# An order-2 Hyena block beside a gated FFN on one core: two projected blocks per FFN product, the second v bank rounded earlier, and output-weight work and last-step DVE work in another order

## The chip, the core and the metric

The kernel runs on one core of a Trainium2 chip. The engines are TensorE (PE, with its weight loads shown apart as PEld), VectorE (DVE), ScalarE (ACT), GpSimd (POOL) and SyncE (SP, which only issues DMAs here). Each engine runs its own list of instructions strictly in order, and the lists meet at semaphores. The metric is device time in microseconds (us), lower is better.

## What is computed

The input is `x`, 1 x 4096 tokens x 256 channels. With `xn` the layer norm of `x`:

```python
x = x + attn(xn) + ffn(xn)

# attn: a second layer norm (gamma, beta), then
proj = layernorm(xn) @ W_in + b_in            # 256 -> 3 x 256: v, x1, x2
y = v
for kern, xi in ((k0, x1), (k1, x2)):
    y = causal_conv(y, kern) * xi             # per channel, 128 taps along the tokens
attn = xn + (y @ W_out + b_out)

# ffn: int32 weights, scaled by 1/127
h = silu(xn @ w_gate.T) * (xn @ w_up.T)       # 256 -> 768
ffn = h @ w_down.T                            # 768 -> 256
```

Results are in float32. The kernel splits each float32 operand into a rounded float16 half and a float16 rest and multiplies the halves, so most operands exist twice.

## The kernel before, in words

There are 32 token blocks of 128 tokens. A **first stage** (up to about 95 us in the trace) normalises, transposes and projects x1. The **main stage** is a loop over 16 groups `G` of 16 channels (L476 to L493 on PE). A **last stage** scales, transposes and projects the gated result y with W_out, 32 blocks.

In group `G` PE does three pieces: the first convolution of the 16 channels beside FFN step 3G (`convolve_beside`, L414), the projection of 16 token blocks for the *next pair* of groups beside FFN step 3G+1 (`project_beside`, L420), and the second convolution beside FFN step 3G+2. A convolution channel is 4 small matmuls against a banded matrix that SP loads from DRAM (`bands`). An FFN step `n` is 4 gate products, 4 up products (512 columns each) and 8 down products (256 columns each) that belong to step n-2 (`ffn_part`, L369). The projections of a group fill two PSUM banks (`bank_p`), 8 blocks in each; "first bank" and "second bank" below are `banks_of(G)` and `banks_of(G) + 1`. Groups 14 and 15 project nothing. Each pair of groups (even, odd) consumes the v and x2 that the pair before it projected. Folds of finished FFN chunks into `res` happen in even groups.

The chain that v takes from the projection to the convolution: `scale_bank` on DVE (L721), `add_bias` on POOL (L999), `round_v` on ACT (L579), `split_v` on POOL (L1005); the first convolution of an even group waits for the last `split_v`.

The chain of a convolution result: `copy_lo` on ACT (L621) copies one half of a `bank_c` bank, `add_halves` on DVE (L851) adds the other half and so frees the bank, `gate_1` or `gate_2` on POOL (L1062, L1068) multiplies with x1 or x2, and between the two convolutions `round_y1` (ACT, L627) and `split_y1` (DVE, L855) make the halves for the second. PE may not write a `bank_c` bank again before `add_halves` of two half-groups earlier is done (L446 to L448): the first convolution of group G+1 waits for `add_halves(G, 1, 0)`. The chain of an FFN step: `silu` (ACT, L607), `hidden` (DVE, L830), `round_h` (ACT, L613), `split_h` (DVE, L835).

The order of the DVE, ACT and POOL work of a group is written out by hand: DVE at L893 to L922, ACT at L631 to L648, POOL at L1071 to L1085. On DVE a group is: `token_max` of the group before (L860), `add_halves(G,0,0)`, `hidden`, `split_h`, `add_halves(G,0,1)`, `split_y1`, `scale_bank` of the first bank, `hidden`, `split_h`, in even groups a fold (L842), `scale_bank` of the second bank, in group 12 `output_weights` (L863), `add_halves(G,1,0)`, `hidden`, `split_h`, `add_halves(G,1,1)`.

## Time and profile before

| | us |
|---|---|
| median of 3 runs | 374.84 |
| lowest and highest | 373.56 and 377.35 |
| profiled execution | 376.25 |
| its span, first to last instruction | 374.4 |
| mean granted TensorE clock | 0.945 of full speed |

| engine | busy us | share |
|---|---|---|
| PE | 314.0 | 84% |
| PEld | 244.9 | 65% |
| DVE | 253.6 | 68% |
| ACT | 183.2 | 49% |
| POOL | 196.6 | 53% |

The profiled execution is 1.4 us above the median. In a timeline row the columns are start, duration, engine, line, operation, output and inputs with their shapes, how many instructions the row merges, and in brackets the idle time of the engine before it with what ended that. A matmul's duration runs past the start of the next one, since matmuls are pipelined: the distance between starts is what one costs. Distances between starts are used below for DVE and ACT too, where an instruction with no wait starts a little before the one ahead of it ends.

### The profile page before, as it was taken

The page shows a single profiled execution, that of the slowest core. Times are in us where ns is not written, and L with a number is a line of the kernel's source. Part 1 is how long each engine was busy: PE and PEld are TensorE (multiplying, and loading weights), DVE is VectorE, ACT ScalarE, POOL GpSimd, SP SyncE. Part 2 cuts the span into 40 slices and gives each one's busy share as a digit, 9 for nine tenths or more (in the row PEclk, how much of TensorE's full clock was granted, in tenths as well). Part 3 has the DMA queues.
Part 4 walks back from the last instruction along what each step waited for, and adds up shares of the span by engine and source line. Part 5 has one row for each costly group of instructions (what it writes and reads, how often), then busy time and mean ns, then how long its engine had stood idle before and what let it go on. Part 6 is the DMA issues. An engine that isn't in the chain of part 4 may idle for free.

```text
span 374.4 us, 11762 instructions
## 1 busy us (share of the span) xinstructions
PE 314.0 (84%) x4940; PEld 244.9 (65%) x4940; DVE 253.6 (68%) x522; ACT 183.2 (49%) x383; POOL 196.6 (53%) x268
## 2 busy tenths in 40 slices
PE   0637593988699889999999999999997997857995
PEld 0426462877477667677777777777765775645994
DVE  1894994788356766666667657667658666576986
ACT  1465363896253434433534444434443344427993
POOL 3697085466566746747657667567564573210000
PEclk9977867899899999999999999999999899996999
DMA  8996100033268758687786786886886768500345
GB/s 251 340 306 218 65 1 4 2 92 137 56 242 374 249 218 320 256 321 279 268 355 237 283 355 227 306 333 222 315 315 247 268 202 339 199 0 3 115 168 170
DMA packets 22072, 81.00 MB, mean 216 GB/s; under 512 B 2050, under 2 KB 13186, under 8 KB 13826
## 3 DMA queue, kind: packets, MB, share of 16 engines
q1 hardware_dynamic: 21026, 79.04, 57.7%
q10 hardware_dynamic: 992, 1.18, 1.0%
q8 instruction: 41, 0.67, 0.7%
q14 instruction: 13, 0.11, 0.1%
HBM read 75.50 MB, written 4.72 MB: 214 GB/s over the span
## 4 chain that ended last, share of the span: by engine, by line
DVE 28%; ACT 18%; POOL 17%; PE 17%; issue 15%; DMA 3%; POOLq 0%; DVEq 0%; SPq 0%; ACTq 0%
PE bank_c L270 6%; DVE sgh L830 6%; ACT hhl L613 5%; DVE vx L721 4%; POOL vx L999 3%; PE bank_g L270 3%; PE bank_u L270 3%; ACT vx L663 3%; POOL x1y L1068 3%; DMA res<-in_L_attn_x 3%; DVE ybuf L851 3%; POOL ybuf L1062 3%; DVE hhl L835 2%; DVE res L842 2%; POOL vhl L1005 2%
## 5 line engine op out<-in xcount | busy, mean ns | idle before, releaser
L270 PE MATMUL bank_d<-wd,hhl 128*128 128x256 f16 x384 | 87.3, 271 | 4.5 <-DVE hhl L835 4.1
L270 PEld LDWEIGHTS bank_p<-wq,xT 128*128 128x128 f16 x1536 | 72.4, 99 | 18.2 <-issue 2.2
L270 PE MATMUL bank_p<-wq,xT 128*128 128x64 f16 x1536 | 82.2, 195 | 1.8 <-issue 1.8
L270 PEld LDWEIGHTS bank_c<-vhl,bands 128*128 128x128 f16 x1024 | 52.7, 98 | 28.5 <-issue 13.4
L270 PE MATMUL bank_c<-vhl,bands 128*128 128x64 f16 (+3 forms) x1024 | 61.4, 187 | 10.2 <-POOL vhl L1005 7.9
L270 PE MATMUL bank_u<-xT,wgu 128*128 128x512 f16 x192 | 66.7, 381 | 0.0
L270 PE MATMUL bank_g<-xT,wgu 128*128 128x512 f16 x192 | 66.7, 381 | 0.0
L270 PEld LDWEIGHTS bank_c<-ybuf,bands 128*128 128x128 f16 x1024 | 51.7, 96 | 19.2 <-issue 3.2
L270 PE MATMUL bank_c<-ybuf,bands 128*128 128x64 f16 (+3 forms) x1024 | 60.1, 184 | 2.7 <-DVE ybuf L855 2.7
L835 DVE TENSOR_TENSOR hhl<-sgh,hhl 128x512 f16<-128x512 f32 x48 | 39.0, 812 | 34.1 <-ACT hhl L613 34.1
L613 ACT CAST hhl<-sgh 128x512 f16<-128x512 f32 x48 | 29.6, 617 | 54.9 <-DVE sgh L830 54.6
L999 POOL TENSOR_TENSOR vx<-vx,bias 128x512 f32<-128x512 f32 x32 | 34.4, 1074 | 41.7 <-DVE vx L721 40.9
L607 ACT ACTIVATE sgh<-bank_g,cst 128x512 f32<-128x512 f32 x48 | 32.7, 681 | 25.7 <-PE bank_g L270 25.6
L270 PEld LDWEIGHTS bank_d<-wd,hhl 128*128 128x128 f16 x384 | 37.0, 97 | 5.9 <-ACT hhl L613 4.4
L270 PE MATMUL bank_c<-wq,xr 128*128 128x256 f16 x192 | 31.3, 308 | 8.3 <-DVE x1y L713 4.5
L1068 POOL TENSOR_TENSOR x1y<-ybuf,vx 128x256 f32<-128x256 f32 x32 | 27.3, 867 | 19.6 <-DVE ybuf L851 19.6
L830 DVE SCALAR_TENSOR_TENSOR sgh<-bank_u,cst,sgh 128x512 f32<-128x512 f32 x48 | 35.6, 742 | 0.0
L851 DVE TENSOR_TENSOR ybuf<-bank_c,xr 128x256 f32<-128x256 f32 x64 | 26.6, 416 | 13.0 <-ACT xr L621 12.5
L1062 POOL TENSOR_TENSOR ybuf<-ybuf,x1y 128x256 f32<-128x256 f32 x32 | 23.3, 728 | 21.2 <-DVE ybuf L851 21.2
L1005 POOL TENSOR_TENSOR vhl<-vx,vhl 128x256 f16<-128x256 f32 x32 | 24.3, 758 | 15.1 <-ACT vhl L579 15.1
L621 ACT COPY xr<-bank_c 128x256 f32<-128x256 f32 x64 | 23.6, 369 | 16.9 <-PE bank_c L270 16.9
L270 PEld LDWEIGHTS bank_c<-wq,xr 128*128 128x128 f16 x192 | 20.5, 111 | 13.6 <-issue 5.3
(167 smaller groups left out, 541.6 us busy)
## 6 DMA issues: line engine op xcount, KB each, us to landing
bands<-taps_seq SPq DMA_DIRECT2D x64, 1024.0 KB, 7.6
out<-res SPq DMA_DIRECT2D x8, 512.0 KB, 2.9
res<-in_L_attn_x SPq DMA_DIRECT2D x3, 1024.0 KB, 10.4
res<-in_L_attn_x SPq DMA_DIRECT2D x2, 512.0 KB, 8.3
bands<-in_L_attn_W_in ACTq DMA_DIRECT2D x1, 768.0 KB, 5.7
bands<-in_L_ffn_w_gate SPq DMA_DIRECT2D x1, 768.0 KB, 10.0
bands<-in_L_ffn_w_up SPq DMA_DIRECT2D x1, 768.0 KB, 10.2
vx<-in_L_ffn_w_down SPq DMA_DIRECT2D x1, 768.0 KB, 10.5
```

The costliest lines, as they stand in the source:

```text
L270: return nc.tensor.matmul(o, w, m, start=start, stop=stop, skip_group_check=True)
L607: nc.scalar.activation(sgh[:, n % 2, :], bank_g[:, :], ACT.Silu, scale=c(C_GS)).then_inc(sg_ready, 1)
L613: nc.scalar.copy(hhl[:, n % 3, 0, :], sgh[:, n % 2, :]).then_inc(hh_ready, 1)
L621: nc.scalar.copy(conv_lo[:, h, :, :], o[:, 1, :, :]).then_inc(lo_copied, 1)
L721: nc.vector.tensor_tensor(vx[:, r % 2, :, :, blocks].rearrange("p i c b -> p (i c) b"), bank_p[n % 2][:, :].rearrange("p (b c) -> p c b", ...
L830: nc.vector.scalar_tensor_tensor(out=sgh[:, n % 2, :], in0=bank_u[:, :], scalar=c(C_HS), in1=sgh[:, n % 2, :], op0=ALU.mult, op1=ALU.mult) ...
L835: nc.vector.tensor_tensor(hhl[:, n % 3, 1, :], sgh[:, n % 2, :], hhl[:, n % 3, 0, :], ALU.subtract).then_inc(hl_ready, 1)
L851: nc.vector.tensor_tensor(y1f[:, h * CH:(h + 1) * CH, :], o[:, 0, :, :], conv_lo[:, h, :, :], ALU.add).then_inc(c_added, 1)
L999: nc.gpsimd.tensor_tensor(tile, tile, off, ALU.add).then_inc(vx_ready, 1)
L1005: nc.gpsimd.tensor_tensor(vhl[:, r % 2, 1, :, blocks], vx[:, r % 2, 0, :, blocks], vhl[:, r % 2, 0, :, blocks], ALU.subtract).then_inc(vl_ ...
L1062: nc.gpsimd.tensor_tensor(y1f[:, chans, :], y1f[:, chans, :], x1y2[:, G * CG + h * CH:G * CG + (h + 1) * CH, :], ALU.mult).then_inc(y1_rea ...
L1068: nc.gpsimd.tensor_tensor(x1y2[:, G * CG + h * CH:G * CG + (h + 1) * CH, :], y1f[:, h * CH:(h + 1) * CH, :], vx[:, r % 2, 1, g * CG + h * ...
```

## The change

Four edits. (1) In `project_beside` two projected blocks stand ahead of each of the 8 gate and up products, and the 8 down products follow alone. (2) On ACT, `round_v` of the second bank stands ahead of `copy_lo(G, 1, 0)`, not behind it. (3) `output_weights` is cut in three: the channel scales in group 8, the scaled weights in group 10, their maximum in group 12. (4) Behind the loop on DVE, the maximum over the first 15 groups is taken while DVE waits for POOL, `hidden(47)` goes ahead of `token_max(15)`, and the scales of y (`st`) are made before `split_h(47)`. The semaphore `ymax_ready` goes.

```diff
--- before.py
+++ after.py
...
@@ -420,12 +420,12 @@
             def project_beside(banks, n, general):
 
                 for i in range(16):
-                    if banks is not None:
-                        m = banks + i // PB
-                        if i % PB == 0:
+                    for j in (2 * i, 2 * i + 1) if banks is not None and i < 8 else ():
+                        m = banks + j // PB
+                        if j % PB == 0:
                             pe.wait_ge(proj_ev, m - 1)
-                        last = project(m, PB * (m % NPB) + i % PB)
-                        if i % PB == PB - 1:
+                        last = project(m, PB * (m % NPB) + j % PB)
+                        if j % PB == PB - 1:
                             last.then_inc(proj_mm, 1)
                     ffn_part(n, i, general)
 
@@ -640,9 +640,9 @@
                     round_v(banks_of(G))
                 if G < NG - 1:
                     silu(SG * G + 2)
-                copy_lo(G, 1, 0)
                 if banks_of(G) is not None:
                     round_v(banks_of(G) + 1)
+                copy_lo(G, 1, 0)
                 if G < NG - 1:
                     round_h(SG * G + 2)
                 copy_lo(G, 1, 1)
@@ -857,10 +857,10 @@
 
             def token_max(G):
                 dve.wait_ge(y2_ready, 2 * (G + 1))
-                nc.vector.tensor_reduce(ymax[:, G, :], x1y2[:, G * CG:(G + 1) * CG, :].rearrange("p c b -> p b c"),
-                                        AX.X, ALU.max, apply_absolute_value=True).then_inc(ymax_ready, 1)
-
-            def output_weights():
+                return nc.vector.tensor_reduce(ymax[:, G, :], x1y2[:, G * CG:(G + 1) * CG, :].rearrange("p c b -> p b c"),
+                                               AX.X, ALU.max, apply_absolute_value=True)
+
+            def output_scales():
 
                 link(nc.vector.tensor_tensor(qch[:, :], sdg[:, 0:2], sdg[:, 2:4], ALU.mult))
                 link(nc.vector.tensor_scalar(qch[:, :], qch[:, :], Y1_SCALE, None, ALU.mult))
@@ -868,10 +868,14 @@
                 link(nc.vector.tensor_tensor(qch[:, :], qch[:, :], kmax[:, 1, :, 0], ALU.mult))
                 link(nc.vector.tensor_tensor(qch[:, :], qch[:, :], kmax[:, 1, :, 1], ALU.mult))
                 link(nc.vector.reciprocal(qch[:, :], qch[:, :]))
+
+            def output_weights():
                 dve.wait_ge(wout_loaded, 16)
                 for k in range(KD):
                     last = nc.vector.tensor_scalar(wout[:, k, :], wout[:, k, :], col(qch, k), None, ALU.mult)
                 link(last)
+
+            def output_maxima():
                 nc.vector.tensor_reduce(pmw[:, 0:1], wout[:, :, :].rearrange("p k n -> p (k n)"), AX.X, ALU.max,
                                         apply_absolute_value=True).then_inc(wo_max, 1)
 
@@ -910,8 +914,12 @@
                     fold(G // 2 - 1)
                 if banks_of(G) is not None:
                     scale_bank(banks_of(G) + 1)
+                if G == NG - 8:
+                    output_scales()
+                if G == NG - 6:
+                    output_weights()
                 if G == NG - 4:
-                    output_weights()
+                    output_maxima()
                 if G == NG - 1:
                     split_output_weights()
 
@@ -920,16 +928,17 @@
                     hidden(SG * G + 2)
                     split_h(SG * G + 2)
                 add_halves(G, 1, 1)
-            token_max(NG - 1)
+
+            earlier = stats[:, :, :].rearrange("p n s -> p (n s)")[:, 0:NB]
+            link(nc.vector.tensor_reduce(earlier, ymax[:, 0:NG - 1, :].rearrange("p g b -> p b g"), AX.X, ALU.max))
             hidden(STEPS - 1)
-            split_h(STEPS - 1)
-
-
-            dve.wait_ge(ymax_ready, NG)
+            link(token_max(NG - 1))
             dve.wait_ge(bout_added, NB)
-            link(nc.vector.tensor_reduce(st[:, 2, :], ymax[:, :, :].rearrange("p g b -> p b g"), AX.X, ALU.max))
+            link(nc.vector.tensor_tensor(st[:, 2, :], earlier, ymax[:, NG - 1, :], ALU.max))
             link(power_of_two(st[:, 0, :], st[:, 2, :], TOP))
             nc.vector.tensor_scalar(st[:, 1, :], st[:, 0, :], c(C_OS), None, ALU.mult).then_inc(st_ready, 1)
+            split_h(STEPS - 1)
+
             dve.wait_ge(st_ready, 1)
             link(nc.vector.reciprocal(st[:, 1, :], st[:, 1, :]))
```

ACT in the steady state, one group from its first `round_v` (L579) on. `vhl<-vx` is `round_v`, `sgh<-bank_g` is `silu`, `xr<-bank_c` is `copy_lo`, `hhl<-sgh` is `round_h`. Before:

```order
L579 CAST vhl<-vx 128x32x8 [waits vx_ready]
L607 ACTIVATE sgh<-bank_g,cst 128x512 [waits hl_ready,gate_mm]
L621 COPY xr<-bank_c 128x256 [waits c_added,conv_mm1]
L579 CAST vhl<-vx 128x32x8 [waits vx_ready]
L613 CAST hhl<-sgh 128x512 [waits down_mm,h_ready]
L621 COPY xr<-bank_c 128x256 [waits c_added,conv_mm1]
```

The same place in the changed kernel:

```order
L607 ACTIVATE sgh<-bank_g,cst 128x512 [waits hl_ready,gate_mm]
L579 CAST vhl<-vx 128x32x8 [waits vx_ready]
L621 COPY xr<-bank_c 128x256 [waits c_added,conv_mm1]
L613 CAST hhl<-sgh 128x512 [waits down_mm,h_ready]
L621 COPY xr<-bank_c 128x256 [waits c_added,conv_mm1]
```

The second `round_v` and the first copy of `bank_c` have changed places; the copy is now queued behind a wait for `vx_ready`, the semaphore of POOL's `add_bias`.

PE in the same group, the projections. `bank_p<-wq,xT` are projection matmuls (6 for a block), `bank_g` and `bank_u` the gate and up products, `bank_d` the down products. Before, around the middle of the piece:

```order
L270 MATMUL bank_p<-wq,xT 128x64 x6
L270 MATMUL bank_u<-xT,wgu 128x512
L270 MATMUL bank_p<-wq,xT 128x64 x6
L270 MATMUL bank_d<-wd,hhl 128x256
L270 MATMUL bank_p<-wq,xT 128x64 x6
```

The end of the piece now:

```order
L270 MATMUL bank_p<-wq,xT 128x64 x12
L270 MATMUL bank_u<-xT,wgu 128x512
L270 MATMUL bank_p<-wq,xT 128x64 x12
L270 MATMUL bank_u<-xT,wgu 128x512
L270 MATMUL bank_d<-wd,hhl 128x256 x8
```

The same instructions are there; both banks are full before the first down product, and the last up product stands behind all 16 blocks, where it stood behind 8.

DVE behind the last `add_halves` (`ybuf<-bank_c,xr`). Before:

```order
L851 TENSOR_TENSOR ybuf<-bank_c,xr 128x256 [waits lo_copied] x2
L860 TENSOR_REDUCE ymax<-x1y 128x32 [waits y2_ready]
L830 SCALAR_TENSOR_TENSOR sgh<-bank_u,cst,sgh 128x512 [waits up_mm,sg_ready]
L835 TENSOR_TENSOR hhl<-sgh,hhl 128x512 [waits hh_ready]
L930 TENSOR_REDUCE lns<-ymax 128x32 [waits bout_added,ymax_ready]
```

And now (the four instructions of `power_of_two` and the scale L939 are unchanged between the two):

```order
L851 TENSOR_TENSOR ybuf<-bank_c,xr 128x256 [waits lo_copied] x2
L933 TENSOR_REDUCE stats<-ymax 128x32
L830 SCALAR_TENSOR_TENSOR sgh<-bank_u,cst,sgh 128x512 [waits up_mm,sg_ready,dve_chain]
L860 TENSOR_REDUCE ymax<-x1y 128x32 [waits y2_ready]
L937 TENSOR_TENSOR lns<-stats,ymax 128x32 [waits bout_added,dve_chain]
```

The long reduction over `ymax` stands ahead of the wait for POOL, a short maximum takes its place, and `split_h` (L835) has gone behind the scales.

## Rows read from the trace of the kernel before

**Rows 1.** Who waited for whom, PE: us in total, times, longest us.

```profile
PE bank_c L270 <- POOL vhl L1005: 7.9, 7, 3.7
```

**Rows 2.** Stretches: start and end, length, busy us by engine, clock, DMA share, GB/s.

```profile
214.22:243.26 29.04, 28.31 (x544) 21.82 (x545) 18.91 (x31) 12.58 (x26) 18.92 (x25) 1.00 0.78 294
290.00:295.00 5.00, 5.00 (x73) 3.36 (x71) 3.15 (x5) 1.84 (x5) 3.68 (x6) 0.70 0.65 239
```

**Rows 3.** Timeline of PE: group 0's projections, then group 8.

```profile
104.51 1.56 PE L270 MATMUL bank_p<-wq,xT 128*128 128x64 f16 x48
...
214.22 0.26 PE L270 MATMUL bank_c<-vhl,bands 128*128 128x64 f16 x4 [0.74 <-POOL vhl L1005]
...
218.55 0.34 PE L270 MATMUL bank_p<-wq,xT 128*128 128x64 f16 x6
...
223.95 0.26 PE L270 MATMUL bank_c<-ybuf,bands 128*128 128x64 f16 x4
...
228.29 0.26 PE L270 MATMUL bank_c<-vhl,bands 128*128 128x64 f16 x4
```

**Rows 4.** Timeline of DVE, groups 8 and 9.

```profile
224.80 1.40 DVE L842 SCALAR_TENSOR_TENSOR res<-bank_d,cst,res 128x512 f32<-128x512 f32 x2
226.12 0.68 DVE L721 TENSOR_TENSOR vx<-bank_p,lns 128x512 f32<-128x512 f32 x1
226.92 0.42 DVE L851 TENSOR_TENSOR ybuf<-bank_c,xr 128x256 f32<-128x256 f32 x1
...
236.73 0.69 DVE L855 SCALAR_TENSOR_TENSOR ybuf<-ybuf 128x512 f16<-128x512 f32 x1 [1.50 <-ACT ybuf L627]
...
239.98 0.68 DVE L721 TENSOR_TENSOR vx<-bank_p,lns 128x512 f32<-128x512 f32 x1
```

**Rows 5.** Timeline of ACT, the end of group 8.

```profile
226.52 0.37 ACT L621 COPY xr<-bank_c 128x256 f32<-128x256 f32 x1 [0.39 <-PE bank_c L270]
227.98 0.40 ACT L579 CAST vhl<-vx 128x256 f16<-128x256 f32 x1 [1.09 <-POOL vx L999]
228.29 0.61 ACT L613 CAST hhl<-sgh 128x512 f16<-128x512 f32 x1
```

**Rows 6.** Timeline of POOL: `add_bias` of the second bank in groups 0 and 9.

```profile
108.62 1.07 POOL L999 TENSOR_TENSOR vx<-vx,bias 128x512 f32<-128x512 f32 x1 [0.15 <-DVE vx L721]
...
240.74 1.08 POOL L999 TENSOR_TENSOR vx<-vx,bias 128x512 f32<-128x512 f32 x1
```

**Rows 7.** Timelines of PE and DVE where groups 13, 14 begin.

```profile
288.86 0.26 PE L270 MATMUL bank_c<-vhl,bands 128*128 128x64 f16 x4 [2.32 <-DVE ybuf L851]
...
313.54 0.26 PE L270 MATMUL bank_c<-ybuf,bands 128*128 128x64 f16 x4 [1.62 <-DVE ybuf L855]
...
303.21 0.42 DVE L851 TENSOR_TENSOR ybuf<-bank_c,xr 128x256 f32<-128x256 f32 x1 [1.58 <-ACT xr L621]
...
312.59 0.69 DVE L855 SCALAR_TENSOR_TENSOR ybuf<-ybuf 128x512 f16<-128x512 f32 x1 [1.50 <-ACT ybuf L627]
```

**Rows 8.** `split_h(3G)` on DVE in groups 8 and 9, and POOL beside it.

```profile
218.95 0.77 DVE L835 TENSOR_TENSOR hhl<-sgh,hhl 128x512 f16<-128x512 f32 x1 [0.68 <-ACT hhl L613]
...
233.72 1.18 DVE L835 TENSOR_TENSOR hhl<-sgh,hhl 128x512 f16<-128x512 f32 x1 [0.69 <-ACT hhl L613]
...
233.62 0.73 POOL L1062 TENSOR_TENSOR ybuf<-ybuf,x1y 128x256 f32<-128x256 f32 x1
```

**Rows 9.** Timelines of DVE, PE and ACT behind the loop.

```profile
333.86 0.74 DVE L830 SCALAR_TENSOR_TENSOR sgh<-bank_u,cst,sgh 128x512 f32<-128x512 f32 x1
...
335.90 1.02 DVE L930 TENSOR_REDUCE lns<-ymax 128x32 f32<-128x512 f32 x1
...
336.13 1.03 PE L270 MATMUL bank_d<-wd,hhl 128*128 128x256 f16 x8 [4.13 <-DVE hhl L835]
339.13 1.23 PE L514 MATMUL bank_p<-ident,vx 128*128 128x128 f32 x4 [1.97 <-ACT vx L655]
...
338.26 1.98 ACT L655 ACTIVATE vx<-x1y,lns 128x256 f32<-128x256 f32 x3 [3.01 <-DVE lns L932]
```

More of the change, by code:

```diff
@@ L180, in hyena_ffn_kernel @@
         conv_mm = [sem(f"conv_mm{i}") for i in range(2)]
-        lo_copied, c_added, y1_ready, y1h_ready, y1l_ready, y2_ready, ymax_ready = (
-            sem("lo_copied"), sem("c_added"), sem("y1_ready"), sem("y1h_ready"), sem("y1l_ready"), sem("y2_ready"), sem("ymax_ready"))
+        lo_copied, c_added, y1_ready, y1h_ready, y1l_ready, y2_ready = (
+            sem("lo_copied"), sem("c_added"), sem("y1_ready"), sem("y1h_ready"), sem("y1l_ready"), sem("y2_ready"))
         gate_mm, up_mm, sg_ready, h_ready, hh_ready, hl_ready, down_mm, folded = (
```

## The prediction

> **What bounds the kernel now.** First I read who waits for whom on PE, then busy time by stretch, then the timelines of PE, DVE, ACT and POOL over one pair of groups. PE waits for little in the main stage: seven times for `split_v`, 7.9 us, of which one of 3.7 is the start of the stage and the other six are about 0.7 each [rows 1]. One pair of groups, 214.22 to 243.26, takes 29.04 us and PE is busy for 28.31 of them at full clock [rows 2]. So PE sets the pace, but not by much, and the question is what the other engines' chain needs for a group.
>
> That chain can be read where it isn't held up by PE. I take it from `add_halves(G-1,1,0)` to `add_halves(G,1,0)`, both on DVE. From 303.21 to 312.59 DVE goes from the first of these to `split_y1`: 9.38 us [rows 7]. From `split_y1` (236.73) to `scale_bank` of the second bank (239.98) it is 3.25 [rows 4]. Even groups add the fold, 224.80 to 226.12: 1.32 [rows 4]. In that whole stretch DVE, ACT and POOL hand work to each other; PE's products are ready before they are asked for. Behind `scale_bank` of the second bank DVE now goes on at once: 0.80 later, at 226.92, it does `add_halves(8,1,0)` [rows 4], for ACT had copied its half at 226.52 [rows 5]. The chain is thus 13.4 us for an odd group and 14.8 for an even one, 28.2 for a pair, as long as PE's own work: the kernel is balanced, with PE a little ahead of the rest in length.
>
> **Edit 2, `round_v` ahead of `copy_lo`, is the one that costs.** `round_v` of the second bank waits for POOL's `add_bias`, which waits for `scale_bank`. In group 8 it began at 227.98, and the copy had been done since 226.52 + 0.37 [rows 5]. Now the copy stands behind it, so `add_halves(G,1,0)` waits for: `scale_bank` to the start of `add_bias`, 239.98 to 240.74, 0.76; `add_bias` 1.08 [rows 4, 6]; 0.03 to ACT; `round_v` to the next on ACT, 227.98 to 228.29, 0.31; the copy 0.37 [rows 5]; 0.03 to DVE. That is 2.58 us where it was about 0.8 (0.03 is my estimate of a hand-over, from `add_bias` ending at 109.69 and the copy's own rows; an error of 0.02 in each is 0.5 over the stage).
>
> At the first look this costs PE little: in group 8 `add_halves(8,1,0)` would end at 226.12 + 2.58 + 0.42 = 229.12, 0.16 later PE could start the convolution of group 9, and it started at 228.29 [rows 3, 4]: 1.0 us of wait. But the delay does not end there. `hidden`, `split_h`, `add_halves(G,1,1)`, `gate_2`, `token_max` and the next group's whole DVE list are behind `add_halves(G,1,0)`, and at their end stands `scale_bank` of the next second bank. The loop is closed, without PE in it: 9.38 + 3.25 + 2.58 = **15.21 us for an odd group, 16.53 for an even one, 31.74 for a pair**, against 29.04. PE's 28.3 us fit into it and no longer set the pace.
>
> How much in all: the loop starts in group 0. There `add_bias` of the second bank runs from 108.62 to 109.69 [rows 6], so the copy is done at 110.40 and `add_halves(0,1,0)` starts at 110.43. Groups 1 to 13 follow: 7 odd, 6 even, 106.5 + 99.2 = 205.6. `add_halves(13,1,0)` then starts at 316.1, where it started at 303.21 [rows 7]: **+12.9 us**. The 303.21 holds PE's irregular stops of this execution, above all the 2.32 us wait in front of group 13 [rows 7] and the half clock behind it; 316.1 holds none, for the loop does not run through PE. Groups 14 and 15 have no banks, run as before and are only moved: the wait for `split_y1` that ends at 313.54 ends at about 326.4.
>
> One term of the loop deserves a second look. `split_h(3G)` took 0.77 us in group 8 and 1.18 in group 9, where it started 0.10 behind POOL's `gate_1` and ended 0.55 behind that one's end [rows 8]. In the new loop `token_max` follows `gate_2` directly in every group, which is the timing of group 9 and also that of the 9.38, so I take the long value everywhere. With the short one in the 6 even groups the sum is 2.5 less. The Trainium skill (SBUF — State Buffer, Who interferes with whom) says that a VectorE instruction with two SBUF inputs waits for a GpSimd instruction that reads SBUF until that one is over. By that rule the long value stays in every group, and the time is 386 rather than 383.5; by the trace both values exist.
>
> **Edit 1, two blocks per product.** The instructions are the same. PE does not slow down in long rows of small matmuls: 48 of them took 1.56 us, some 29 ns each [rows 3], and the eight down products behind them are 107 ns each ((1.03 - 0.17) / 8, [rows 9], 0.17 being the part of a duration that overlaps). The piece of 5.40 us (218.55 to 223.95, [rows 3]) stays 5.40. Inside it the banks come earlier and the last up product later, at 5.40 - 0.86 = 4.54 us, plus 0.2 to reach DVE. Earlier banks bring nothing: `scale_bank` of the second bank had started at 226.12 when PE had left the piece at 223.95 [rows 3, 4], so DVE was late and not PE. The later up product could cost: in group 8 `hidden(25)` started 2.04 before the fold, at 222.76 (from `hidden` at 333.86 to what stands behind `split_h` at 335.90 it is 2.04, [rows 9]), and it would now start at 223.3. In the longer loop this is covered: `hidden` comes 9.38 + 3.25 - 2.04 = 10.6 us behind `add_halves(G-1,1,0)`, and the last up product 0.6 to 0.7 + 4.33 (the first convolution, 214.22 to 218.55, [rows 3]) + 4.74 = 9.8. Cost 0, with 0.8 us of cover; without edit 2 it would be up to 0.5 us per even group.
>
> **Edit 3, output weights in three groups.** In group 12 they held PE for 2.32 us [rows 7], and the clock was 0.70 in the five us from 290 [rows 2]. Each third now falls into the 1.9 us that DVE idles before `add_halves(G,1,0)`. All three together were the 2.32 plus the 0.95 that `add_halves` had in hand (226.92 + 0.42 against 228.29, [rows 3, 4]), 3.3 us, so a third fits. Cost 0 to 0.5; the gain is already in the 316.1.
>
> **Edit 4, the tail.** The long reduction (1.02 at 335.90) and the 2.04 from `hidden` to it leave the way to the scales [rows 9]; `token_max` comes about 0.5 later because of `hidden`, and a short maximum of about 0.2 is added (estimates: `hidden` takes 0.67 of distance, and starts ahead of POOL's end). The scales come 2.3 earlier, 335.9 for 338.26. Then `split_h` (0.7) delays the last down products, which start at 336.7, not 336.13, and end at 337.6; the transposes start there, not at 339.13 [rows 9]: 1.5 earlier on PE, 2.3 on ACT. I take -1.9 between them.
>
> **Sum.** +12.9 - 1.9 = +11.0 on the span: 385.4, and 387.2 for the execution, which had 376.25. The profiled execution is 1.4 above the median, so the median would be 385.8; a stray stop of PE would partly show, so I say **386.0**, 11.2 us or 3.0% more.
>
> **Rivals.**
> - *The delay does not feed back* (0.07). Some slack that I don't see absorbs it, and only the direct 1.0 us in each of 7 even groups is paid: +7, less the 2.3 and some 2 of half clock of group 12, less 1.9: 375.5, no change. For it: DVE is busy for only 18.91 of 29.04 us [rows 2]. Against: each idle piece of it has ACT or POOL behind it.
> - *Faster* (0.06). The second bank is scaled so much earlier that `add_bias` ends before PE's convolution half does, and rounding first costs nothing. It decides at 1.45 us (227.98 against 226.52, [rows 5]). Then the six waits of 0.7, group 12's 4.3 and the tail's 1.9 go: 374.8 - 10.4 = 364.4. Against: PE isn't what `scale_bank` waits for.
> - *The clock falls too* (0.08). PE's idle time per pair grows from 0.7 to 3.4 us. After 0.74 us the clock stayed at 1.00, and it fell after 2.32 [rows 2, 3, 7]. If half clock came in every pair, PE's 28.3 us would fill the 31.7 and some convolutions come late: +0.5 to 1 per pair, 390 to 393.
> - *My forecast*, the closed loop, 0.79; its own range 381 to 390 (the 2.5 of `split_h`, 0.2 per group in the hand-overs, 0.5 to 2 of stray stops).
>
> The range of 379 to 391 takes in the forecast, part of the clock case and the lower edge for a loop that is a little shorter. A change under 1% (3.7 us) can't be told from none here. Faster by over 1%: 0.08 (the second rival and a little of the unknown). Within 1%: 0.06. Slower by over 1%: 0.86.
>
> **What would show it.** Right: the pair takes 31.7 us; PE waits for DVE `ybuf` L851 about 1.2 us at the start of every odd group, and for `split_v` still, about 1.2; the down products of a new chunk wait for the fold; ACT's L621 follows L579; `hidden` never waits for PE in the projection piece. Wrong: a pair of about 29 us, PE's waits for `split_v` gone, or `scale_bank` waiting for PE.

## The result: 3.6% slower

The changed kernel takes 388.98 us (median of 4 runs, 388.1 to 391.25) beside 374.2 us for the kernel before (4 runs, 372.04 to 377.35): ratio 1.036, 95% interval 1.031 to 1.042. The forecast was 386.0 in a range of 379 to 391. The profiled execution of the changed kernel is the longest of its four, 391.25; its span is 389.4 where that of before was 374.4. All times below are positions in that span.

### The profile page after: what moved, and what is told of

Its sections match the earlier page's. It is cut to its first block, busy times and chain, and to the rows that moved or that the text cites. A ratio compares the mean times of both kernels' runs of the same rounds, so it can differ in the third digit from the quotient of the medians.

```text
span 389.4 us, 11764 instructions
## 1 busy us (share of the span) xinstructions
PE 316.9 (81%) x4940; PEld 246.4 (63%) x4940; DVE 254.7 (65%) x523; ACT 181.9 (47%) x383; POOL 193.1 (50%) x268
## 4 chain that ended last, share of the span: by engine, by line
DVE 31%; PE 21%; ACT 16%; issue 15%; POOL 13%; DMA 3%; DVEq 0%; SPq 0%; ACTq 0%
DVE sgh L830 6%; PE bank_c L270 6%; ACT hhl L613 5%; PE bank_p L270 4%; DVE ybuf L851 4%; DVE vx L721 4%; DVE hhl L835 3%; PE bank_g L270 3%; POOL vx L1008 3%; PE bank_u L270 3%; PE bank_d L270 3%; ACT vx L663 3%; DMA res<-in_L_attn_x 3%; DVE res L842 3%; POOL ybuf L1071 2%
## 5 line engine op out<-in xcount | busy, mean ns | idle before, releaser
L270 PE MATMUL bank_d<-wd,hhl 128*128 128x256 f16 x384 | 73.1, 273 | 10.0 <-DVE res L842 5.4
L270 PE MATMUL bank_c<-vhl,bands 128*128 128x64 f16 (+3 forms) x1024 | 60.4, 185 | 17.3 <-POOL vhl L1014 9.4
L270 PEld LDWEIGHTS bank_c<-vhl,bands 128*128 128x128 f16 x1024 | 51.2, 97 | 35.9 <-issue 20.2
L270 PEld LDWEIGHTS bank_p<-wq,xT 128*128 128x128 f16 x1536 | 62.4, 99 | 15.3 <-issue 2.4
L270 PE MATMUL bank_p<-wq,xT 128*128 128x64 f16 x1536 | 70.0, 195 | 0.0
L835 DVE TENSOR_TENSOR hhl<-sgh,hhl 128x512 f16<-128x512 f32 x48 | 40.2, 837 | 32.2 <-ACT hhl L613 32.2
L1008 POOL TENSOR_TENSOR vx<-vx,bias 128x512 f32<-128x512 f32 x32 | 34.4, 1073 | 41.1 <-DVE vx L721 40.5
L851 DVE TENSOR_TENSOR ybuf<-bank_c,xr 128x256 f32<-128x256 f32 x64 | 26.6, 417 | 29.4 <-ACT xr L621 29.3
L1077 POOL TENSOR_TENSOR x1y<-ybuf,vx 128x256 f32<-128x256 f32 x32 | 23.3, 729 | 38.8 <-DVE ybuf L851 37.9
L270 PE MATMUL bank_c<-wq,xr 128*128 128x256 f16 x192 | 30.1, 300 | 8.6 <-DVE x1y L713 5.9
L830 DVE SCALAR_TENSOR_TENSOR sgh<-bank_u,cst,sgh 128x512 f32<-128x512 f32 x48 | 35.7, 743 | 1.2 <-PE bank_u L270 1.2
L1014 POOL TENSOR_TENSOR vhl<-vx,vhl 128x256 f16<-128x256 f32 x32 | 24.2, 757 | 16.2 <-ACT vhl L579 16.2
L579 ACT CAST vhl<-vx 128x256 f16<-128x256 f32 x32 | 12.9, 404 | 35.1 <-POOL vx L1008 35.1
```

Of the source, the lines that this page charges most:

```text
L270: return nc.tensor.matmul(o, w, m, start=start, stop=stop, skip_group_check=True)
L830: nc.vector.scalar_tensor_tensor(out=sgh[:, n % 2, :], in0=bank_u[:, :], scalar=c(C_HS), in1=sgh[:, n % 2, :], op0=ALU.mult, op1=ALU.mult) ...
L835: nc.vector.tensor_tensor(hhl[:, n % 3, 1, :], sgh[:, n % 2, :], hhl[:, n % 3, 0, :], ALU.subtract).then_inc(hl_ready, 1)
L851: nc.vector.tensor_tensor(y1f[:, h * CH:(h + 1) * CH, :], o[:, 0, :, :], conv_lo[:, h, :, :], ALU.add).then_inc(c_added, 1)
L1008: nc.gpsimd.tensor_tensor(tile, tile, off, ALU.add).then_inc(vx_ready, 1)
L1014: nc.gpsimd.tensor_tensor(vhl[:, r % 2, 1, :, blocks], vx[:, r % 2, 0, :, blocks], vhl[:, r % 2, 0, :, blocks], ALU.subtract).then_inc(vl_ ...
```

## The profile after

**The pair of groups.** These are stretches of two groups each, with the same columns as [rows 2]:

```profile
160.63:192.36 31.73, 28.70 (x544) 21.86 (x545) 19.14 (x31) 12.48 (x26) 18.19 (x25) 1.00 0.75 267
192.36:224.11 31.75, 28.75 (x544) 22.05 (x545) 19.16 (x31) 12.48 (x26) 18.21 (x25) 1.00 0.73 266
```

PE is busy for 28.7 us (28.3 before), but the pair takes 31.7 and not 29.0. The forecast's sum for the loop was 31.74.

**Who PE waits for,** the rows that answer to [rows 1] (us in total, times, longest):

```profile
PE bank_c L270 <- POOL vhl L1014: 9.4, 8, 3.7
PE bank_c L270 <- DVE ybuf L851: 7.9, 7, 1.2
...
PE bank_d L270 <- DVE res L842: 5.4, 6, 0.9
PE bank_d L270 <- DVE hhl L835: 4.6, 1, 4.6
...
PE bank_c L270 <- DVE ybuf L855: 3.8, 2, 2.4
```

PE now waits for `add_halves` (L851) at the start of each odd group, seven times for 0.97 to 1.23; before it did so once, the 2.32 of [rows 7]. The six waits for the fold (L842), about 0.9 each, are new too; the kernel before had one of 0.4. Those for `split_v` (L1014) have grown from some 0.7 to 1.0. On PE's timeline, in order: the fold at the end of group 6, then the starts of groups 7, 8 and 9:

```profile
205.86 0.27 PE L270 MATMUL bank_d<-wd,hhl 128*128 128x256 f16 x1 [0.90 <-DVE res L842]
...
208.77 0.26 PE L270 MATMUL bank_c<-vhl,bands 128*128 128x64 f16 x4 [1.12 <-DVE ybuf L851]
...
224.11 0.26 PE L270 MATMUL bank_c<-vhl,bands 128*128 128x64 f16 x4 [0.98 <-POOL vhl L1014]
...
240.63 0.26 PE L270 MATMUL bank_c<-vhl,bands 128*128 128x64 f16 x4 [1.22 <-DVE ybuf L851]
```

**The loop itself.** DVE's timeline from `add_halves(5,1,0)` (191.67) over `add_halves(6,1,0)` (208.20) to `add_halves(7,1,0)` (223.42):

```profile
191.67 0.42 DVE L851 TENSOR_TENSOR ybuf<-bank_c,xr 128x256 f32<-128x256 f32 x1 [1.89 <-ACT xr L621]
...
208.20 0.43 DVE L851 TENSOR_TENSOR ybuf<-bank_c,xr 128x256 f32<-128x256 f32 x1 [1.89 <-ACT xr L621]
...
214.57 1.19 DVE L835 TENSOR_TENSOR hhl<-sgh,hhl 128x512 f16<-128x512 f32 x1 [0.69 <-ACT hhl L613]
...
217.59 0.69 DVE L855 SCALAR_TENSOR_TENSOR ybuf<-ybuf 128x512 f16<-128x512 f32 x1 [1.50 <-ACT ybuf L627]
...
220.84 0.68 DVE L721 TENSOR_TENSOR vx<-bank_p,lns 128x512 f32<-128x512 f32 x1
223.42 0.42 DVE L851 TENSOR_TENSOR ybuf<-bank_c,xr 128x256 f32<-128x256 f32 x1 [1.90 <-ACT xr L621]
```

And ACT and POOL between the last two of these rows:

```profile
222.71 0.41 ACT L579 CAST vhl<-vx 128x256 f16<-128x256 f32 x1 [1.62 <-POOL vx L1008]
223.02 0.37 ACT L621 COPY xr<-bank_c 128x256 f32<-128x256 f32 x1
```

```profile
221.60 1.07 POOL L1008 TENSOR_TENSOR vx<-vx,bias 128x512 f32<-128x512 f32 x1 [0.15 <-DVE vx L721]
```

From 208.20 to `split_y1` at 217.59 it is 9.39 us (forecast 9.38), from there to `scale_bank` of the second bank at 220.84 3.25 (3.25), and from there to `add_halves(7,1,0)` 2.58 (2.58): `add_bias` at 221.60, `round_v` at 222.71, the copy behind it at 223.02. The odd loop is 15.22 us. The even one, 191.67 to 208.20, is 16.53. `split_h` of the first step took 1.19 here and 1.20 in group 8, so the long value of [rows 8] is there in both parities. In [rows 4, 5] the same `add_halves` started 0.80 behind `scale_bank`; it now starts 2.58 behind it.

**Where the 15.0 us of the span are.** Both spans are cut at the same instructions: the first convolution of the main stage, `add_halves(0,1,0)`, `add_halves(13,1,0)` and the last two `add_halves`.

| stretch | before | after | difference | forecast |
|---|---|---|---|---|
| to the first convolution (code unchanged) | 98.44 | 99.97 | +1.53 | 0 |
| to `add_halves(0,1,0)` | 10.45 | 12.55 | +2.10 | +1.5 |
| 13 groups, to `add_halves(13,1,0)` | 194.32 | 206.34 | +12.02 | +11.3 |
| to the last two `add_halves` | 27.79 | 29.02 | +1.23 | 0 |
| to the end | 43.40 | 41.52 | -1.88 | -1.9 |

The forecast's start and loop make its +12.9 together (the difference is rounding). From the first convolution to the end it is 13.5 us against a forecast of 11.0. Four rows of DVE carry these: `hidden(1)` in group 0, and `add_halves(G,1,0)` of groups 0, 1 and 13:

```profile
107.90 0.75 DVE L830 SCALAR_TENSOR_TENSOR sgh<-bank_u,cst,sgh 128x512 f32<-128x512 f32 x1 [0.82 <-PE bank_u L270]
...
112.52 0.42 DVE L851 TENSOR_TENSOR ybuf<-bank_c,xr 128x256 f32<-128x256 f32 x1 [1.89 <-ACT xr L621]
...
128.20 0.42 DVE L851 TENSOR_TENSOR ybuf<-bank_c,xr 128x256 f32<-128x256 f32 x1 [1.89 <-ACT xr L621]
...
318.86 0.42 DVE L851 TENSOR_TENSOR ybuf<-bank_c,xr 128x256 f32<-128x256 f32 x1 [1.89 <-ACT xr L621]
```

**Group 14** has a longer wait than before, 2.39 for `split_y1` where [rows 7] had 1.62, and half clock behind it. The wait itself costs nothing: PE came to it sooner, and in both kernels this convolution starts 10.3 behind `add_halves(13,1,0)`. What costs is the clock: from there to the last two `add_halves` it is 18.70 us, where it was 17.46 with a granted clock of 1.00 from 312 to 320. PE's timeline, then two windows:

```profile
329.18 0.26 PE L270 MATMUL bank_c<-ybuf,bands 128*128 128x64 f16 x4 [2.39 <-DVE ybuf L855]
```

```profile
330.00:332.00 2.00, 2.00 (x18) 1.05 (x17) 1.72 (x3) 0.70 (x2) 0.00 (x0) 0.50 0.32 131
332.00:334.00 2.00, 2.00 (x33) 1.37 (x32) 0.61 (x2) 0.60 (x2) 0.00 (x0) 0.78 0.00 0
```

**The tail.** DVE, with the long reduction (L933) and `hidden` (L830) ahead of the last `token_max` (L860), the scales (L939), and `split_h` (L835) behind them; then PE and ACT:

```profile
348.54 0.95 DVE L933 TENSOR_REDUCE stats<-ymax 128x32 f32<-128x480 f32 x1
349.53 0.75 DVE L830 SCALAR_TENSOR_TENSOR sgh<-bank_u,cst,sgh 128x512 f32<-128x512 f32 x1
350.20 1.01 DVE L860 TENSOR_REDUCE ymax<-x1y 128x32 f32<-128x512 f32 x1
351.25 0.19 DVE L937 TENSOR_TENSOR lns<-stats,ymax 128x32 f32<-128x32 f32 x1
...
352.51 0.24 DVE L939 TENSOR_SCALAR lns<-lns,cst 128x32 f32<-128x32 f32 x1
352.66 0.69 DVE L835 TENSOR_TENSOR hhl<-sgh,hhl 128x512 f16<-128x512 f32 x1
```

```profile
353.49 0.58 PE L270 MATMUL bank_d<-wd,hhl 128*128 128x256 f16 x2 [4.62 <-DVE hhl L835]
355.15 0.63 PE L514 MATMUL bank_p<-ident,vx 128*128 128x128 f32 x2
```

```profile
352.78 0.74 ACT L655 ACTIVATE vx<-x1y,lns 128x256 f32<-128x256 f32 x1 [1.85 <-DVE lns L939]
355.82 0.37 ACT L663 CAST vx<-bank_p 128x256 f16<-128x256 f32 x1 [1.05 <-PE bank_p L514]
```

The last down products wait for `split_h`, as before, and the transposes start 1.66 behind their start; ACT's first blocks start at once behind the scales. The stretch is 1.9 shorter.

## The experiments

Medians are of 4 or 10 runs on the same chip as the kernel before. The sessions' medians for before are 375.02, 376.04 and 374.9; so compare by the ratio. `pair` is a stretch of two groups without a stop of PE, as in [rows 2], where before has 29.04. In the kernels with edit 3 the pairs that begin with groups 8 and 10 are left out of it; they are told below.

| kernel | us | ratio to before, 95% | pair |
|---|---|---|---|
| edit 2 alone | 390.17 | 1.041 (1.033 to 1.049) | 31.7 |
| edits 1, 3, 4 | 375.38 | 1.001 (0.997 to 1.004) | 29.6 |
| edits 3, 4 | 373.17 | 0.994 (0.990 to 0.997) | 29.0 |
| edit 1 alone | 379.41 | 1.012 (1.006 to 1.018) | 29.65 |
| change, fold behind the second bank | 381.3 | 1.016 (1.008 to 1.024) | 30.4 |
| change, edit 2 in odd groups only | 381.77 | 1.019 (1.009 to 1.028) | 30.4 |
| change, fewer down products | 389.53 | 1.036 (1.026 to 1.045) | 31.7 |
| before, fewer down products | 374.86 | 0.998 (0.994 to 1.002) | 29.0 |
| change, `scale_bank` ahead of `split_h` | 379.23 | 1.010 (1.004 to 1.017) | 30.0 |
| edits 3, 4 and two moves | 371.06 | 0.987 (0.979 to 0.996) | 29.4 |
| edits 3, 4 and three moves | 366.01 | 0.977 (0.970 to 0.984) | 28.15 |
| all four edits and three moves | 366.18 | 0.978 (0.971 to 0.986) | 28.15 to 28.5 |

### Which edit costs: edit 2 alone, and all without it

Edit 2 alone is this on the kernel before, and the second kernel is the change with these lines as they were:

```diff
-                copy_lo(G, 1, 0)
                 if banks_of(G) is not None:
                     round_v(banks_of(G) + 1)
+                copy_lo(G, 1, 0)
```

> The kernel before with edit 2 alone (round_v of the second bank ahead of copy_lo). Closed-loop theory: a pair of groups takes 31.7 us although nothing else is changed, group 12 adds about 1.5 us (its 3.4 us of output-weight work less the 1.9 us that DVE idles there), and the tail stays as it was: 374.2 + 13 + 1.5 + 1.9, about 391, between 388 and 394. Rival A (the delay is paid once per even group and does not feed back): 374.2 + 7 = 381. Rival B (edit 1, the late up product, is what made the changed kernel slow): no more than 377.

> The changed kernel with edit 2 undone (copy_lo first again). Closed-loop theory: the loop is open again and the pair is near 29.5 us, for the late up product of edit 1 costs up to 0.5 us in each even group; edits 3 and 4 give back 2 to 5 us: 374, between 371 and 377. Rival A: 389 - 7 = 382. Rival B: 385 or more, since edit 1 is still there.

Measured 390.17 and 375.38. Edit 2 carries the whole loss. That it loses slightly more alone than with the others is not clear of the intervals; in the traces both kernels take the same from the first convolution on (289.6 and 289.4). Edit 2 alone pays 1.5 more in group 12, where the output weights' work adds to its loop (18.0, not 16.5), and 1.3 more in the tail; it saves 0.6 at the start, 0.9 in the other groups up to 13, and 1.2 in groups 14 and 15. The pair of the first, then that of the second:

```profile
189.43:221.04 31.61, 28.64 (x544) 21.92 (x545) 19.04 (x31) 12.48 (x26) 18.06 (x25) 1.00 0.73 267
```

```profile
124.99:154.62 29.63, 28.47 (x545) 21.91 (x546) 19.86 (x31) 12.58 (x26) 18.49 (x25) 1.00 0.76 289
```

### Edits 3 and 4, and edit 1 alone

The first is the change without edits 1 and 2; the second is the kernel before with edit 1's lines alone:

```diff
-                    if banks is not None:
-                        m = banks + i // PB
+                    for j in (2 * i, 2 * i + 1) if banks is not None and i < 8 else ():
+                        m = banks + j // PB
...
```

> The kernel before with edits 3 and 4 alone. All theories: the pair stays 29.0 us. Group 12's wait of 2.3 us and the half clock behind it go, and the tail is 1.9 us shorter; in groups 8, 10 and 12 a part of the work may still hold add_halves up, by 0.5 to 1 us in all: 371, between 369 and 373. If the half clock falls somewhere else instead: 373.

> The kernel before with edit 1 alone (two projected blocks ahead of each down product). Theory: up products and hidden come late in the projection piece and the chain of DVE, which had no slack, pays for it, about 0.3 to 0.6 us in a pair and 0.5 once in group 0: 1.5 to 3.5 us slower than the kernel before. Rival (there is cover for it, as the prediction's cost of 0 says): within 1 us of the kernel before. Second rival (banks that come earlier help the chain): 2 us or more faster.

Edits 3 and 4 gain 0.65% (2.4 us of the session's 375.02), not 4, and 373.17 is just above the expected range. The tail is 1.7 shorter, and group 12's stop came back whole: its pair takes 29.1 where it took 32.4. But two other pairs got longer. That of groups 8 and 9, with `output_scales`, took 31.1 (215.40 to 246.51), and that of groups 10 and 11, with the scaling of the weights, 29.85. In the first of these PE also had a stop of 0.97 that waited for nothing the profile shows. Edits 1, 3, 4 have 31.1 (with a stop of 0.91) and 30.45 there, against their 29.6. So without edit 2, the edit that moves the output weights' work gives back most of what it gains. Edit 1 alone costs 1.2% (interval 0.6 to 1.8), somewhat more than the 1.5 to 3.5 us I gave it; the spans differ by 2.6. Its pair:

```profile
169.55:199.20 29.65, 28.62 (x548) 22.02 (x544) 19.62 (x30) 12.78 (x26) 18.55 (x24) 1.00 0.75 285
```

That is 0.6 us per pair, about what the prediction had for a kernel without edit 2 (up to 0.5 per even group). The kernels with edits 3 and 4, 375.38 with edit 1 against 373.17 without, differ by 2.2 the same way. With edit 2 there, edit 1 costs next to nothing per pair: 31.6 to 31.8 without it, 31.7 to 31.9 with it.

### Is the loop closed without PE? Fewer down products

If PE isn't in the loop, less work for PE changes nothing. In both kernels the products of h's rest are left out (192 of 384), and with them a part of the result:

```diff
-                for j in ((0,) if i % 2 == 0 else range(1, len(terms))):
+                for j in ((0,) if i % 2 == 0 else ()):
...
-                              h == HB - 1 and j == len(terms) - 1)
-                if i == 7:
+                              h == HB - 1 and j == 0)
+                if i == 6:
```

> The changed kernel with half of its down products left out (those of h's rest), which leaves out a part of the result. PE does 4 products of 107 ns less per step, 24 or 2.6 us less per pair of groups; nothing changes on DVE, ACT or POOL. Theory (a loop DVE, POOL, ACT, DVE without PE sets the pace): the pair stays 31.7 us, PE only waits more, and the time is 388 to 389. Rival (PE sets the pace, and its added waits are the cost): the pair gets up to 2.6 us shorter, and the time is 370 to 372.

> The kernel before with the same half of the down products left out. If the kernel before was balanced, PE 28.3 us per pair and the other engines' chain 28.2, the pair falls from 29.0 to only about 28.6 and the time by 2 to 5 us, to 370 to 373. If PE alone set its pace and the other engines had slack, the pair falls to 26.5 and the time to 356 to 358.

The change with fewer products: the same columns, one pair.

```profile
159.60:191.31 31.71, 26.31 (x520) 19.60 (x521) 19.14 (x31) 12.48 (x26) 18.21 (x25) 1.00 0.73 270
```

PE has 2.4 us less to do and the pair takes 31.71, the same to 0.02. Its other pairs take 31.8 to 32.3: the longest has two stops of PE, 1.50 and 1.23, that wait for nothing shown, and two have half clock in them (the last section has the first of these). The median, 389.53, is 0.5 above the expected 388 to 389, and nowhere near the 370 to 372 of the rival. This is the plainest evidence for the loop. Before with fewer products, here two pairs in one stretch:

```profile
124.16:182.20 58.04, 52.24 (x1040) 39.54 (x1041) 37.61 (x61) 24.95 (x52) 37.81 (x49) 1.00 0.77 290
```

29.02 each, with 26.1 of PE. I had expected a small gain, and there is none (ratio 0.998). So the down products didn't set the pace of the kernel before either. What does can be followed from one start of an even group to the next. PE waits for `split_v`:

```profile
PE bank_c L270 <- POOL vhl L1005: 11.9, 8, 3.7
```

```profile
124.16 0.26 PE L270 MATMUL bank_c<-vhl,bands 128*128 128x64 f16 x4 [1.52 <-POOL vhl L1005]
...
126.72 0.37 ACT L621 COPY xr<-bank_c 128x256 f32<-128x256 f32 x1 [0.39 <-PE bank_c L270]
...
152.24 0.67 POOL L1005 TENSOR_TENSOR vhl<-vx,vhl 128x256 f16<-128x256 f32 x1 [0.51 <-ACT vhl L579]
...
153.16 0.26 PE L270 MATMUL bank_c<-vhl,bands 128*128 128x64 f16 x4 [1.51 <-POOL vhl L1005]
```

The chain is PE's for 2.56 us, the first half of the convolution, which `copy_lo` waits for. From there the trace's chain of releases runs over ACT, DVE and POOL alone, through both groups, to the last `split_v` that PE waits for: 29.0 us in all. The kernel before has the same chain, from 185.17 over a copy at 187.74 to 214.22. The down products left out stand beside the second half of that convolution and later, off this chain. So PE is in this loop, with 2.6 of its 28.3 us; the run shows that its down products don't set the pace, and for the rest of its work, off the chain, it is an argument from the trace.

### Where in the loop the time lies: the fold, the parity, `scale_bank`

Three kernels take a known piece out of the loop of the change. The first puts the fold behind the second bank, the second has edit 2 in odd groups only, the third puts the second bank ahead of `split_h` and the fold.

```diff
-                if G >= 2 and G % 2 == 0:
-                    fold(G // 2 - 1)
                 if banks_of(G) is not None:
                     scale_bank(banks_of(G) + 1)
+                if G >= 2 and G % 2 == 0:
+                    fold(G // 2 - 1)
```

> The changed kernel, all four edits, with the fold of the even groups moved behind scale_bank of the second bank, into the 1.9 us that DVE idles there. Closed-loop theory: the loop of an even group loses its 1.32 us, so a pair takes about 30.4 us, and 6 to 7 even groups give 7 to 9 us: 381, between 379.5 and 383. PE's down products then wait longer for the fold, since the fold is later, and that costs nothing as they are not in the loop. Rival A or any theory in which PE or its waits set the pace: the fold comes later and PE's wait for it grows by 0.6 us per pair, so 389 to 393.

```profile
157.26:187.64 30.38, 28.46 (x545) 21.91 (x546) 19.13 (x31) 12.58 (x26) 18.16 (x25) 1.00 0.77 280
```

381.3: the pair is 1.35 shorter, the fold's 1.32, and PE now waits up to 1.5 for the fold instead.

```diff
+                if G % 2 == 0:
+                    copy_lo(G, 1, 0)
                 if banks_of(G) is not None:
                     round_v(banks_of(G) + 1)
-                copy_lo(G, 1, 0)
+                if G % 2 == 1:
+                    copy_lo(G, 1, 0)
```

> The changed kernel, with v's second bank rounded ahead of the copy in odd groups only; even groups have the old order. Theory: the loop is 15.2 us in an odd group and 14.8 or PE's own 14.2 to 14.6 in an even one, so a pair is 30.0 to 30.3 and the time 379 to 381. Rival (the cost of the order is paid once, in any group): 388. Second rival (only the even groups, which have the fold too, lose): 375.

```profile
155.60:185.97 30.37, 28.62 (x545) 21.99 (x545) 19.08 (x31) 12.57 (x26) 18.54 (x25) 1.00 0.73 275
```

381.77, 0.8 above the range. The pair is 1.36 shorter than the change's 31.73 and 0.74 longer than the 29.63 without edit 2 at all, so both parities pay, and both rivals are out.

```diff
                 hidden(SG * G + 1)
+                if banks_of(G) is not None:
+                    scale_bank(banks_of(G) + 1)
                 split_h(SG * G + 1)
                 if G >= 2 and G % 2 == 0:
                     fold(G // 2 - 1)
-                if banks_of(G) is not None:
-                    scale_bank(banks_of(G) + 1)
```

> The changed kernel with one move on DVE: scale_bank of the second bank right behind hidden of the second step, ahead of its split_h and of the fold. Theory (the loop runs through scale_bank, add_bias, round_v and the copy): the loop loses split_h's 0.6 to 1.1 us in each group and the fold's 1.3 in the even ones: pairs of 29.2 to 29.8 us, and 376 to 380. Rival (the loop runs through PE's banks, so scale_bank can't start earlier): 386 to 389.

```profile
186.92:216.95 30.03, 28.46 (x544) 21.91 (x545) 19.15 (x31) 12.48 (x26) 18.12 (x25) 1.00 0.77 289
```

379.23, within what was expected, with a pair that is 0.2 longer than I had worked out. The even loop lost 1.5 (16.53 to 15.02), but the odd one only 0.2 (15.21 to 15.02). POOL is in the way there: in the trace `scale_bank` of the second bank starts at 197.48, but `add_bias` for it only at 199.44, behind `split_v` of the first bank (198.60), 1.96 later where it was 0.76. That is what the POOL move below takes away. The edit's cost goes with how late `add_bias` of the second bank ends.

### A version that beats both

If the pace of before is a chain over `scale_bank` and `split_v`, a shorter chain should let PE run without waits. On the kernel before with edits 3 and 4: `scale_bank` of the second bank as just shown, and on POOL both `add_bias` ahead of both `split_v`:

```diff
                     add_bias(banks_of(G))
-                    split_v(banks_of(G))
                     add_bias(banks_of(G) + 1)
+                    split_v(banks_of(G))
                     split_v(banks_of(G) + 1)
```

> The kernel before with edits 3 and 4, and two moves that the balance points to: DVE's scale_bank of the second bank right behind hidden of the group's second step and ahead of its split_h, and POOL's two add_bias ahead of its two split_v. Theory (a chain through scale_bank and split_v makes each of PE's waits for split_v, and a shorter chain takes them away): the pair is 28.4 to 28.6 us, no wait for split_v behind the first is over 0.2, and the time is 366 (364 to 369). Rival (PE's irregular stops, not the chain, make these waits): the time of edits 3 and 4 alone, 373.

371.06, 2 above the range, with a pair of 29.4 where 28.4 to 28.6 was expected. The waits for `split_v` behind the first have gone, as expected. Another took their place: 1.1 us for the fold in each even group, since `split_h` ahead of it ran beside POOL's `add_bias` and took 1.60.

```profile
PE bank_d L270 <- DVE res L842: 6.0, 6, 1.1
...
PE bank_c L270 <- POOL vhl L1014: 4.0, 2, 3.7
```

```profile
224.14 1.60 DVE L835 TENSOR_TENSOR hhl<-sgh,hhl 128x512 f16<-128x512 f32 x1
225.66 0.74 DVE L842 SCALAR_TENSOR_TENSOR res<-bank_d,cst,res 128x512 f32<-128x512 f32 x1
```

So the third move puts the fold ahead of that `split_h`, and a last kernel has the same three moves on the change with all four edits:

```diff
+                if G >= 2 and G % 2 == 0:
+                    fold(G // 2 - 1)
                 split_h(SG * G + 1)
-                if G >= 2 and G % 2 == 0:
-                    fold(G // 2 - 1)
```

> The kernel of three moves on top of edits 3 and 4 (the kernel before, edits 3 and 4, scale_bank of the second bank behind hidden, both add_bias ahead of both split_v on POOL, and now the fold ahead of split_h of the second step too). With the first two moves PE's only wait of each pair was 1.1 us for the fold. Theory: it goes, and nothing takes its place: pairs of 28.4 us and 364 to 367. Rival (the fold ahead delays add_halves or split_h for as long): 370 to 372. Second rival (the fold now waits for PE's down products): slower than 372.

> The changed kernel, all four edits in it, with the same three moves. Theory (edit 2 costs only what add_bias ends later than PE's convolution half; the moves bring add_bias some 3 us forward): most of edit 2's cost is gone, pairs of 28.6 to 29.2, 367 to 372. Rival (rounding ahead of the copy costs by itself, 13 us): 377 or more.

366.01 and 366.18, 2.3% and 2.2% below before. The pair of the first, then of the second:

```profile
167.68:195.83 28.15, 28.15 (x548) 21.83 (x544) 20.27 (x30) 12.69 (x27) 18.08 (x25) 1.00 0.78 299
```

```profile
152.73:181.25 28.52, 28.31 (x548) 21.90 (x544) 20.36 (x30) 12.65 (x27) 18.53 (x25) 1.00 0.77 296
```

In the first PE is busy for the whole pair: now it is PE's work that sets the pace. The pair of groups 8 and 9, with `output_scales`, still takes 29.4 and 29.55. With the same moves edit 2 costs nothing that can be measured, and edit 1 neither. The order on ACT isn't bad in itself; it costs by how much `add_bias` of the second bank ends later than PE's half convolution. That was the condition of the prediction's second rival, 1.45 us in [rows 5], and the moves bring it about: in the last kernel's trace `round_v` of the second bank runs from 207.21 to 207.61 and the copy behind it starts at 207.69, 0.48 behind `round_v` where the change has 0.31, so it is not held by it.

## Why the prediction was right, and where it was off

- **The total:** from the first convolution on +13.5 us for a forecast of +11.0. The loop is in those 13.5 as forecast; the 2.5 that are missing are 0.6 of edit 1 in group 0, 0.7 in groups 1, 8 and 10, and 1.2 in groups 14 and 15, all told below.
- **Edit 2, the closed loop: right,** in place and in size. Its three terms, 9.38, 3.25 and 2.58, were measured as 9.39, 3.25 and 2.58; the even loop 16.53 as 16.53; the pair 31.74 as 31.73. The loop without PE is shown by the kernel with fewer down products. *The delay does not feed back* is refuted by it and by edit 2 alone.
- **The long `split_h` in every group: right.** 1.19 and 1.20 in both parities. `split_h` took 1.19 where POOL's `gate_1` (214.48 to 215.21) ran beside it and 0.69 at 220.23, where POOL was idle when it began. The Trainium skill (SBUF — State Buffer, Who interferes with whom) says that such a VectorE instruction waits until GpSimd's is over; the trace agrees about: `split_h` at 214.57 lost 0.50, and `gate_1` had 0.64 left to run.
- **"PE a little ahead of the rest in length": wrong.** Before with fewer down products has the same pair. The 28.2 of the open chain left out that the chain closes on itself, from `split_v` through the first half of PE's convolution to `copy_lo`, and is then 29.0 long. The forecast didn't hang on it, since the loop of the change is longer than either.
- **Edit 1 at nothing: right per pair, wrong at the start.** `hidden(1)` waited 0.82 for PE in group 0, where I had said `hidden` never would. I had taken the cover of 0.8 from the running loop; the first group has no first convolution with products beside it and no such cover. `add_halves(0,1,0)` came 0.56 later than worked out; with edit 2 alone it came when worked out, 11.99 behind the first convolution. In group 1 `hidden(4)` waited 0.37 (at 123.58), but there PE had stood for 1.19 at 120.26 with nothing released to wait for, so this is not of edit 1 alone: group 1's loop, 112.52 to 128.20, was 15.68 and not 15.2.
- **Edit 3, "a third fits": wrong in size, but cheap here.** The three parts are not thirds. `output_scales` takes 2.08 us (237.98 to 240.06), more than the 1.9 that DVE idles, and the loops of groups 8 and 10 were 16.64 where their kind has 16.53. With group 1 that is the 0.7 by which the 13 groups exceed 205.6. That the gain is within the loop's sum was right. Without edit 2 the same work costs more: with edits 3, 4 and three moves the pair of groups 8 and 9 has no stop of PE without a cause and is still 1.26 longer than its kind, 0.70 of it a wait for `add_halves`.
- **Edit 4: right in sum,** -1.88 for -1.9; four traces without edit 4 have 42.7 to 43.4 us behind the last two `add_halves`, ten with it 41.1 to 41.8. The way there was not quite the one forecast. Counted from the last two `add_halves`, ACT's first block comes 2.36 earlier (forecast 2.3), but PE's transposes 0.86 and not 1.5: PE had stood for 4.62, and the granted clock was 0.50 while it did the last down products (353.4 to 355.2), where the forecast had them at full clock. Further on PE makes up for it: its transposes into `bank_u` start 9.64 behind the last two `add_halves`, where they started 11.41 behind, for the clock is back at 1.00 from 357 on, 9.1 behind, and was so only from 345 on before, 14.0 behind. That the guess between 1.5 and 2.3 met the sum so closely is luck.
- **Groups 14 and 15 "only moved": wrong by 1.2 us.** Half clock followed the wait of 2.39 in front of group 14's second convolution. That is the *clock falls too* rival, once and not in each pair: beside waits of 1.0 and 1.2 the pair's granted clock stayed at 1.00.
- **The remaining 1.5 us** of the span is the first stage, whose code is the same: the first convolution began between 97.6 and 100.0 in the traces of these kernels, with or without any of the edits. It is not of the change. The medians differ by as much as the spans (14.8 and 15.0), and no trace shows the first stage of the other runs, so how much of it the median holds stays open.

## What to carry to other kernels

Before an instruction is moved ahead of another on an in-order engine, follow the later one's result until it comes back to what the earlier one waits for. If it comes back, the distance around is the new period, and all its terms can be read from the trace before. Which engine sets the pace isn't told by its busy share: leave a tenth of its work out and look whether the period moves; it tells only of the work left out, so follow the chain in the trace too. And move first what shortens the loop; then the same reordering may be free.

## What the runs showed of the hardware

- **The clock stood most short waits, not all.** With fewer down products in the change PE was idle for 5.4 of the 31.71 us shown, in single waits of up to 1.57, and the granted clock was 1.00 throughout. Five times in that trace a wait of 1.0 for the fold is followed, about 3 later, by one of 1.6 to 1.7 for `add_halves`. After three of the five (at 175.99, 239.71 and 271.53) the clock stayed at 1.00; after the other two (207.69 and 303.25) it was half for some 3 us: 0.50 from 208 to 210, where PE had been busy for 0.44 of the 2 us before.
  Behind single waits of 2.32, 2.37, 2.39 and 2.59 (before, the fold behind the second bank, the change, edit 2 alone) it was 0.50 within about a microsecond; behind one of 2.03 (edit 2 alone, 327.26) it stayed at 1.00. So the length of one wait doesn't decide it.
- **Waits of PE that nothing explains.** Most traces have one or two stops of PE in the main stage with nothing released to wait for: 1.84 in the kernel before (132.24), 1.19 in the change (120.26), 1.56 and 0.97 with edits 3 and 4, up to 2.25 with fewer down products. Some recur: the 1.84 and the 1.56 stand 33.8 and 33.5 behind the first convolution, both in group 2. They make single pairs up to 2 us longer, and their cause is open.
- **A VectorE subtraction beside a GpSimd addition:** 0.69 us alone, 1.19 where it began shortly behind a POOL instruction, and 1.60 where it began 0.01 behind POOL's `add_bias` (224.14; that one ran from 224.13 to 225.19). The loss is the other's remainder, about (0.91 of 1.05), and whether the fold stood behind it was worth 5 us between two and three moves. In the odd groups of the same kernel it was POOL that lost: `split_h` began first, at 209.87, and took 0.68, and `add_bias` at 210.03 took 1.45 for its 1.07.
